# Squared lengths reloaded during the projection, the shift made and stored with the bound, and the first unit's keys loaded in that stage

## Chip, core and metric

One NeuronCore of a Trainium2 chip runs the whole program. The metric is the device time of one execution in microseconds. In a list of DMAs, "128x3327" is 128 rows of 3327 elements on the on-chip side, one row for each memory partition. Every element here is a 4-byte float.

## Reference, cut to what matters

Four graph layers run over N = 3327 nodes with 128 features; each adds its output to x and normalizes the rows. Only layer 1 matters here, a multi-head attention whose reshape makes 128 "batches" with 8-wide heads:

```python
q = (x @ Wq.T).reshape(d, n, h)          # d = 128 batches, n = 3327, h = 8
k = (x @ Wk.T).reshape(d, n, h)
v = (x @ Wv.T).reshape(d, n, h)
a = jnp.einsum('dnh,dmh->dnm', q, k) * scale
a = a + spatial_encoding + edge_encoding  # both are adj
a = jax.nn.softmax(a, axis=2)
out = jnp.einsum('dnm,dmh->dnh', a, v)
```

The kernel subtracts a shift from every row of scores before the exponential. The shift comes from a bound: the length of a query times the greatest length of a key of its batch.

## The kernel before, in words

Stages follow one another; every stage is a block of code for each engine, and a barrier of all engines stands between blocks.

- **Adjacency and first layer** (`adjacency_phase`, `first_phase`). The adjacency is turned and written to DRAM as `adj_t`, with some blocks also as `factors` (exponentials). The transposed x is left in `proj.x_t` and `proj.x_two`. At the very start SyncE (SP) loads x itself: 25 blocks of 128 rows in one DMA (line 226), and the last block, 127 rows of 512 bytes, in another (line 229).
- **Projection** (`projection_phase`, lines 479 to 613). 26 units, queries and keys in turn. For a unit TensorE makes two blocks of 1024 columns, ScalarE copies them rounded (line 579) and squares them (line 582), VectorE makes the rest of the rounding (line 612) and sums the squares (line 613). SP stores the parts, 2 MB (line 527, to `q_parts` or `k_parts`), and the squared lengths, 128 KB (line 530, to `q_norms` or `k_norms`). Three buffers carry the parts (`PART_BUFS`): ScalarE and VectorE start unit u only when both stores of unit u - 3 have landed (the semaphores `stored[b]`). After every fourth unit the values `v_ext` are made and stored too (lines 538 and 540).
- **Bound** (`bound_phase`, lines 741 to 794). SP loads all squared lengths back, 128 batches by 3327, in two DMAs (lines 757 and 758), then issues the 26 adjacency blocks of the first chunk (line 851, `AdjRing.load`). VectorE takes the greatest key length (line 769) and multiplies, ScalarE takes the root, VectorE makes `top`, the shift. GpSimd (POOL) sets the key tiles to one and reduces over the partitions, and VectorE writes a flag that says whether the bound suffices.
- **Row maximum** (`row_max_phase`) runs only when the flag says so; with these inputs it does not run.
- **Shift** (`shift_phase`, lines 797 to 820). VectorE splits `top` into two rounded parts (lines 817 and 819), and SP stores each, 1.66 MB, to `q_shift` and waits until both have landed.
- **Attention** (`attention_phase`, from line 860). Units in pairs: 32 units of four batches in the first chunk, then 3 times 128 units of one batch. For each unit SP loads keys, queries and shift rows into one of two buffers (`load`, lines 957 to 971: for each of four shares two key DMAs of 16 rows, four query DMAs of 8 rows and one shift DMA of 2 rows), and the values (`load_v`). SP's order at the start is: unit 0, unit 1, the 13 large adjacency blocks of the next chunk (lines 1013 and 1014), then a loop that loads unit d + 2 once unit d is scored (line 1028).

SP's queue is one list that it works through in order: a DMA is issued when all before it have been issued and its waits have passed. The stores that set the order of the projection are these:

```python
sp.wait_ge(rested, 2 * u + 2)     # then the 2 MB of parts, line 527
sp.wait_ge(normed, 2 * u + 2)     # then the squared lengths, line 530
```

Of the kernel before, what the change touches and what calls it, by code (L numbers as in the profile page):

```python
# [12 lines left out]
F32R = mybir.dt.float32r  # L13
# [40 lines left out]
SHARE = WIDTH // 4  # L54
DVE_SLOTS = 2
# [3 lines left out]
FINISH_AT = 9  # L59

# [123 lines left out]
def adjacency_phase(nc, keep, x_in, w0, b0, b2, att_src, att_dst, adj, adj_t, o_rows, layer, proj):  # L184
# [294 lines left out]
def projection_phase(nc, keep, proj, parts_of, norms_of, v_ext):  # L479
# [3 lines left out]
    with ExitStack() as stack:  # L483
# [38 lines left out]
        def _(sp):  # L522
            for u in range(units):
# [18 lines left out]
            for b in range(PART_BUFS):  # L542
                sp.wait_ge(stored[b], len(range(b, units, PART_BUFS)) * 2 * LOAD)
# [94 lines left out]
def row_max_phase(nc, keep, adj, k_parts, q_parts, top, k_rows):  # L638

    k_of, q_of = by_batch(k_parts), by_batch(q_parts)  # L640
    with ExitStack() as stack:
        mem = Memory(nc, stack)
        nat = mem.sb("max_nat", [P, NP])
# [8 lines left out]
        topped, top_turned, top_copied = mem.sems("max_topped", 2), mem.sem("max_top_turned"), mem.sem("max_top_copied")  # L652
        ps = keep.ps
# [7 lines left out]
        def _(sp):  # L661
            sp.wait_ge(padded, 1)
            with sp.Fori(0, BLOCKS) as i:
# [8 lines left out]
                with sp.Fori(0, pairs) as t:  # L672
                    for b in range(2):
                        d = 2 * t + b
                        sp.wait_ge(topped[b], i * pairs + t)
                        load_k(sp, k_tile[b], 0, k_of[d], loaded[b])
                        load_q(sp, q_tile[b], 0, P, q_of[d, :, bass.ds(i * P, P)], loaded[b])

# [17 lines left out]
        @block.gpsimd  # L696
        def _(pool):
            nc.gpsimd.memset(nat[:, N:NP], 0.0).then_inc(padded, 1)
# [9 lines left out]
        def _(dve):  # L708
# [29 lines left out]
            v.memset(top[:, N:NP], 0.0)  # L738


def bound_phase(nc, keep, q_norms, k_norms, top, flag, ring, k_tile):

    with ExitStack() as stack:
        mem = Memory(nc, stack)
        q_len, k_len = mem.sb("b_q_len", [P, N]), mem.sb("b_k_len", [P, N])
        k_top, small = mem.sb("b_k_top", [P, 1]), mem.sb("b_small", [P, 2])
        most, all_most = mem.sb("b_most", [P, 2]), mem.sb("b_all_most", [P, 2])
        k_loaded, q_loaded = mem.sem("b_k_loaded"), mem.sem("b_q_loaded")  # L750
        squared, rooted = mem.sem("b_squared"), mem.sem("b_rooted")
# [3 lines left out]
        @block.sync  # L755
        def _(sp):
            sp.dma_start(k_len[:, :], k_norms[0:BATCHES * N].rearrange("(d n) -> d n", n=N)).then_inc(k_loaded, LOAD)
            sp.dma_start(q_len[:, :], q_norms[0:BATCHES * N].rearrange("(d n) -> d n", n=N)).then_inc(q_loaded, LOAD)
            for part in range(len(ADJ_PARTS)):
                ring.load(sp, 0, part, True)  # L760

        @block.vector
        def _(dve):
            v = nc.vector
            link = Chain(dve, chain)
            v.memset(top[:, N:NP], 0.0)
            v.reduce_max(most[:, 1:2], keep.absmax[:, :], AX.X).then_inc(mosts, 1)
            dve.wait_ge(k_loaded, LOAD)
            link(v.reduce_max(k_top[:, :], k_len[:, :], AX.X))
            dve.wait_ge(q_loaded, LOAD)  # L770
            v.tensor_scalar(q_len[:, :], q_len[:, :], k_top[:, 0:1], None, ALU.mult).then_inc(squared, 1)
            dve.wait_ge(rooted, 1)

            v.reduce_max(most[:, 0:1], q_len[:, :], AX.X).then_inc(mosts, 1)
            link(v.tensor_scalar(top[:, 0:N], q_len[:, :], ROUND, HIGH / SCALE, ALU.mult, ALU.subtract))
            link(v.tensor_scalar(top[:, 0:N], top[:, 0:N], 0.0, None, ALU.max))
            dve.wait_ge(most_known, 1)
            link(v.tensor_scalar(small[:, 0:1], all_most[:, 0:1], BOUND / (SCALE * ROUND), None, ALU.is_le))
            link(v.tensor_scalar(small[:, 1:2], all_most[:, 1:2], ADJ_BOUND, None, ALU.is_le))
# [3 lines left out]
        @block.scalar  # L783
        def _(act):
            act.wait_ge(squared, 1)
            nc.scalar.activation(q_len[:, :], q_len[:, :], ACT.Sqrt).then_inc(rooted, 1)

        @block.gpsimd
        def _(pool):
            for b in range(2):  # L790
                nc.gpsimd.memset(k_tile[b][:, :], 1.0)  # L791
                nc.gpsimd.memset(ring.keys[b], 1.0)
            pool.wait_ge(mosts, 2)
# [3 lines left out]
def shift_phase(nc, keep, top, q_shift):  # L797


    with ExitStack() as stack:  # L800
        mem = Memory(nc, stack)
        part = [mem.sb(f"s_part{s}", [P, NP]) for s in range(SPLITS)]
        rounded, rested, stored = mem.sem("s_rounded"), mem.sem("s_rested"), mem.sem("s_stored")
        block = stack.enter_context(nc.Block())

        @block.sync
        def _(sp):
            sp.wait_ge(rounded, 1)
            sp.dma_start(q_shift[0], part[0][:, :]).then_inc(stored, LOAD)
            sp.wait_ge(rested, 1)  # L810
            sp.dma_start(q_shift[1], part[1][:, :]).then_inc(stored, LOAD)
            sp.wait_ge(stored, SPLITS * LOAD)

        @block.vector
        def _(dve):
            v = nc.vector
            v.tensor_scalar(part[0][:, :].bitcast(F32R), top[:, :], -1.0, None, ALU.mult).then_inc(rounded, 1)
            dve.wait_ge(rounded, 1)
            v.scalar_tensor_tensor(out=part[1][:, :].bitcast(F32R), in0=top[:, :], scalar=-1.0,
                                   in1=part[0][:, :].bitcast(F32R), op0=ALU.mult, op1=ALU.subtract).then_inc(rested, 1)  # L820
# [7 lines left out]
class AdjRing:  # L828
# [4 lines left out]
    def __init__(self, mem, adj_t, factors):  # L833
        self.adj_t, self.factors = adj_t, factors
        self.tile = mem.sb("adj_ring", [P, ADJ_SLOTS * WIDTH])
        self.loaded = mem.sems("adj_ring_loaded", len(ADJ_PARTS))
        self.part_of = [n for n, (begin, end) in enumerate(ADJ_PARTS) for _ in range(begin, end)]
        self.keys = [self.tile[:, WIDTH * at:WIDTH * at + NP] for at in KEYS_AT]
# [21 lines left out]
def attention_phase(nc, keep, ring, k_tile, pool_blocks, k_parts, q_parts, q_shift, v_ext, o_rows):  # L860
    k_of, q_of = by_batch(k_parts), by_batch(q_parts)

# [3 lines left out]
    shift_of = q_shift.rearrange("s d n -> d s n")  # L866
# [39 lines left out]
    with ExitStack() as stack:  # L906
        mem = Memory(nc, stack)
        q_tile = [mem.sb(f"{name}q{b}", [P, WIDTH // 2]) for b in range(2)]
# [4 lines left out]
        loaded = [mem.sems(f"{name}loaded{b}_", 2) for b in range(2)]  # L913
# [7 lines left out]
        halves_of_rows = ((LOWER, BANK), (0, 0))  # L921
        keys = [(k_tile[b], ring.keys[b]) for b in range(2)]
# [33 lines left out]
        def _(sp):  # L956
            def load(c, d, b):
                at, half = CHUNKS[c][0] * P, WIDTH // 2
                for (row, bank), sem in zip(halves_of_rows, loaded[b]):
                    if many(c) == 1:  # L960
                        first = at + (half if bank else 0)
                        given = [(d, k_tile[b], q_tile[b][:, :], slice(first, first + half))]
                    else:
# [780 lines left out]
```

## Time and profile before

| | us |
|---|---|
| median of 3 runs | 11097.77 (11095.53 to 11099.23) |
| the profiled execution | 11102.6 |
| its span | 11100.5 |
| projection's stores, first to last issue | 417 to 655 |
| bound and shift stages | 662.7 to about 700.5 |
| first score matmul of the attention | 722.41 |

The profiled execution took 2.1 us more than its span and 4.8 us more than the median. Times in the trace count from the start of the span. A timeline row gives the start, the duration, the engine and line, what was done (out<-in), and in brackets how long the engine had been idle and what ended that. "SPq" is a DMA being issued by SP; its duration is the time SP spent on issuing it. The DMA share is the mean busy share of 16 DMA engines; it can read a few per cent above 1 when they are full.

### The profile page before, as it was taken

The page shows a single profiled execution, that of the slowest core. Times are in us where ns is not written, and L with a number is a line of the kernel's source. Part 1 is how long each engine was busy: PE and PEld are TensorE (multiplying, and loading weights), DVE is VectorE, ACT ScalarE, POOL GpSimd, SP SyncE. Part 2 cuts the span into 40 slices and gives each one's busy share as a digit, 9 for nine tenths or more (in the row PEclk, how much of TensorE's full clock was granted, in tenths as well). Part 3 has the DMA queues.
Part 4 walks back from the last instruction along what each step waited for, and adds up shares of the span by engine and source line. Part 5 has one row for each costly group of instructions (what it writes and reads, how often), then busy time and mean ns, then how long its engine had stood idle before and what let it go on. Part 6 is the DMA issues. An engine that isn't in the chain of part 4 may idle for free. (4 is left out here: it accounts for less than half of the span.)

```text
span 11100.5 us, 306999 instructions
## 1 busy us (share of the span) xinstructions
PE 10004.4 (90%) x115286; PEld 4524.1 (41%) x115286; DVE 9838.4 (89%) x9022; ACT 10281.2 (93%) x7161; POOL 7990.3 (72%) x3346
## 2 busy tenths in 40 slices
PE   6859989999999999899999999998999999999988
PEld 5525543333333333333333333333333333333383
DVE  7469989999999999899999999998999999999958
ACT  3559999999999999899999999999999999999916
POOL 0038878888888888788888888887888888888800
PEclk7979999999999999999999999999999999999999
DMA  9987753333333333433333333334333333333264
GB/s 386 319 225 101 100 85 48 49 50 50 50 49 48 48 50 50 93 48 49 50 50 50 49 48 48 50 50 94 49 47 50 50 50 49 49 48 48 46 208 177
DMA packets 426842, 902.84 MB, mean 81 GB/s; under 512 B 86887, under 2 KB 349038, under 8 KB 379790
## 3 DMA queue, kind: packets, MB, share of 16 engines
q1 hardware_dynamic: 426732, 901.33, 40.3%
q8 instruction: 74, 1.21, 0.0%
q14 instruction: 36, 0.29, 0.0%
HBM read 745.35 MB, written 155.64 MB: 81 GB/s over the span
## 5 line engine op out<-in xcount | busy, mean ns | idle before, releaser
L1198 DVE SCALAR_TENSOR_TENSOR a_probs<-ps,adj_ring 128x1024 f32<-128x1024 f32 x7488 | 8858.6, 1221 | 786.4 <-PE ps L1086 635.1
L1172 POOL TENSOR_TENSOR a_pool_probs<-a_pool_probs,adj_ring 128x1024 f32<-128x1024 f32 x3328 | 7974.0, 2396 | 1895.6 <-ACT a_pool_probs L1156 1856.6
L1159 ACT ACTIVATE a_probs<-a_probs 128x2048 f32<-128x2048 f32 (+1 forms) x3328 | 8701.5, 2615 | 52.2 <-DVE a_probs L1198 52.0
L1156 ACT ACTIVATE a_pool_probs<-ps 128x1024 f32<-128x1024 f32 x3328 | 5010.2, 1505 | 49.9 <-PE ps L1086 49.9
L1086 PE MATMUL ps<-a_q,a_k 34*128 34x512 f32 (+1 forms) x21632 | 4094.9, 446 | 816.4 <-ACT a_pool_probs L1156 614.7
L1106 PE MATMUL ps<-a_probs,a_v 128*9 128x256 f32 x59904 | 3859.7, 380 | 0.0
L1086 PEld LDWEIGHTS ps<-a_q,a_k 34*128 34x128 f32 x21632 | 1795.3, 185 | 3490.5 <-ACT a_pool_probs L1156 1632.5
L1106 PEld LDWEIGHTS ps<-a_probs,a_v 128*9 128x9 f32 x59904 | 1579.3, 91 | 1601.8 <-issue 201.3
L1106 PE MATMUL ps<-a_pool_probs,a_v 128*9 128x256 f32 x26624 | 2068.2, 382 | 1.5 <-POOL a_pool_probs L1172 1.5
L1106 PEld LDWEIGHTS ps<-a_pool_probs,a_v 128*9 128x9 f32 x26624 | 395.5, 88 | 973.9 <-issue 937.4
L597 POOL MEMSET v_rows<- 128x512 f32 x2 | 1.9, 1038 | 405.5 <-POOLq L90 405.5
L1086 PE MATMUL ps<-a_q,adj_ring 34*128 34x256 f32 x1664 | 221.3, 279 | 0.0
L1616 POOL MEMSET e_nat<- 128x1 f32 x3 | 0.2, 99 | 300.2 <-POOLq L90 300.2
L1183 DVE COPY a_o<-ps 128x256 f32<-128x256 f32 x417 | 177.1, 425 | 30.0 <-PE ps L1106 5.2
L292 ACT ACTIVATE tr<-ps 128x1664 f32<-128x1664 f32 x52 | 78.4, 1555 | 131.2 <-DMA adj_t<-tr 114.9
L279 PE MATMUL ps<-ident,nat 128*128 128x128 f32 x676 | 120.7, 360 | 81.1 <-ACT tr L292 77.1
L791 POOL MEMSET a_k<- 128x3328 f32 x2 | 5.7, 2872 | 253.8 <-POOLq L90 253.8
L411 PE MATMUL ps<-g0z,g0tile 128*128 128x128 f32 x1352 | 156.1, 278 | 13.5 <-DMA g0tile<-adj_t 13.5
L411 PEld LDWEIGHTS ps<-g0z,g0tile 128*128 128x128 f32 x1352 | 154.7, 195 | 13.7 <-DMA g0tile<-adj_t 13.7
L1086 PEld LDWEIGHTS ps<-a_q,adj_ring 34*128 34x128 f32 x1664 | 160.1, 189 | 0.0
L1579 PE MATMUL ps<-e_both,e_h 128*128 128x512 f32 (+2 forms) x364 | 152.1, 569 | 7.1 <-DVE e_both L1639 7.1
L1434 PE MATMUL ps<-g2z,g2tile 128*128 128x128 f32 x1352 | 155.0, 277 | 1.3 <-PEq L90 1.3
(174 smaller groups left out, 2187.5 us busy)
## 6 DMA issues: line engine op xcount, KB each, us to landing
a_k<-k_parts SPq DMA_DIRECT2D x1664, 208.0 KB
a_q<-q_parts SPq DMA_DIRECT2D x3072, 16.0 KB
a_v<-v_ext SPq DMA_DIRECT2D x384, 117.0 KB, 2.1
adj_t<-tr SPq DMA_DIRECT2D x26, 1664.0 KB, 20.6
g0tile<-adj_t SPq DMA_DIRECT2D x26, 1664.0 KB, 9.7
g2tile<-adj_t SPq DMA_DIRECT2D x26, 1664.0 KB
nat<-in_adj SPq DMA_DIRECT2D x25, 1663.5 KB, 19.0
e_nat<-in_adj SPq DMA_DIRECT2D x25, 1663.5 KB, 7.0
```

The source lines that it names most:

```text
L279: ins = nc.tensor.transpose(ps[:, col:col + P], nat[b][:, P * j:P * (j + 1)], keep.ident[:, :])
L292: nc.scalar.activation(tr[b][:, HALF * P * h:HALF * P * (h + 1)], ps[:, half * h:half * h + HALF * P], ACT.Copy).then_inc(copied[h], 1)
L411: ins = nc.tensor.matmul(acc[i % ACC_BUFS], layer.tile[b][:, j, :], z[:, j, :], start=j == 0, stop=j == BLOCKS - 1)
L1086: ins = nc.tensor.matmul(ps[:, at:at + half], keys[b][n][row:row + SCORE_ROWS, P * j:P * (j + 1)].bitcast(F32R), q_tile[b][row:row + SCORE ...
L1106: ins = nc.tensor.matmul(acc[b][32 * g:32 * g + VG, :], v_tile[b][0:rows_of[j], 3 - g if several else 0, j, :], p[:, SHARE * g:SHARE * (g ...
L1156: nc.scalar.activation(probs(k), score(j), ACT.Exp, scale=SCALE).then_inc(scores_exped, 1)
L1159: nc.scalar.activation(sums_of(k), sums_of(k), ACT.Exp, scale=2.0).then_inc(sums_exped, 1)
L1172: nc.gpsimd.tensor_tensor(beside(c, probs(k)), beside(c, probs(k)), adj_of(c, j), ALU.mult).then_inc(multiplied, 1)
L1183: v.tensor_copy(o_tile[b][:, :], acc[b]).then_inc(acc_read, 1)
L1198: v.scalar_tensor_tensor(out=beside(c, probs(k)), in0=beside(c, score(j)), scalar=SCALE / 2, in1=adj_of(c, j), op0=ALU.mult, op1=ALU.add). ...
L1434: ins = nc.tensor.matmul(acc[i % ACC_BUFS], second.tile[b][:, j, :], second.z[:, j, :], start=j == 0, stop=j == BLOCKS - 1)
L1579: ins = nc.tensor.matmul(ps[:, at:to], h[0:rows, i, :], both[i % 2][0:rows, at:to], start=begin and to < NP, stop=end, skip_group_check=True)
```

## The change

The squared lengths are loaded back during the projection, in four steps of two DMAs (`load_norms`, behind units 9, 15 and 20 and at the end), into the two tiles that later hold keys. The steps take batches 0 to 28, 29 to 58, 59 to 87 and 88 to 127, so 29, 30, 29 and 40 rows. The bound stage makes both parts of the shift itself, in halves of the columns, with a ReLU on ScalarE in place of two operations on VectorE, and SP stores them there; `shift_phase` is gone. SP also loads unit 0's keys and queries in the bound stage, between the second and the third part of the adjacency. The attention waits for the stored shift (`shift_stored`) and then loads unit 0's four shift rows. In each later unit the four shift loads come behind all key and query loads. The tiles `shift0`, `shift1` and `top` live in the bound stage, one of four adjacency buffers shares memory with `x_two`, and the class `AdjRing` becomes `Ahead`.

```diff
+NORMS_AT = (9, 15, 20)
+NORM_LOADS = 2 * (len(NORMS_AT) + 1)
...
-        nat = [mem.sb(f"nat{b}", [P, NP]) for b in range(NAT_BUFS)]
+        nat = [mem.sb(f"nat{b}", [P, NP]) for b in range(NAT_BUFS - 1)]
+        nat.append(proj.x_two.rearrange("p t k r -> p (t k r)"))
...
+            def load_norms(u):
+
+                for b in range(PART_BUFS):
+                    sp.wait_ge(stored[b], len(range(b, u + 1, PART_BUFS)) * 2 * LOAD)
+                first, end = given[0], min(BATCHES, (u + 1) // 2 * rows * P // N)
+                given[0] = end
+                for to, of in zip(lengths, norms_of):
+                    sp.dma_start(to[first:end, 0:N], of[first * N:end * N].rearrange("(d n) -> d n", n=N)
+                                 ).then_inc(norms_loaded, LOAD)
...
-            for b in range(PART_BUFS):
-                sp.wait_ge(stored[b], len(range(b, units, PART_BUFS)) * 2 * LOAD)
+                if u in NORMS_AT:
+                    load_norms(u - PART_BUFS)
+            load_norms(units - 1)
...
-            sp.dma_start(k_len[:, :], k_norms[0:BATCHES * N].rearrange("(d n) -> d n", n=N)).then_inc(k_loaded, LOAD)
-            sp.dma_start(q_len[:, :], q_norms[0:BATCHES * N].rearrange("(d n) -> d n", n=N)).then_inc(q_loaded, LOAD)
-            for part in range(len(ADJ_PARTS)):
-                ring.load(sp, 0, part, True)
+            for part in range(2):
+                ahead.load(sp, 0, part, True)
+            sp.wait_ge(cleared, 2)
+            ahead.load_keys(sp, 0, 0, 0)
+            sp.wait_ge(rounded, 3)
+            sp.dma_start(q_shift[0], parts[0][:, :]).then_inc(ahead.shift_stored, LOAD)
+            sp.wait_ge(rested, 3)
+            sp.dma_start(q_shift[1], parts[1][:, :]).then_inc(ahead.shift_stored, LOAD)
+            for part in range(2, len(ADJ_PARTS)):
+                ahead.load(sp, 0, part, True)
...
+            dve.wait_ge(norms_loaded, NORM_LOADS * LOAD)
+            v.reduce_max(k_top[:, :], k_len[:, 0:N], AX.X).then_inc(k_topped, 1)
...
+            for n, h in enumerate(cols):
+                dve.wait_ge(topped, n + 1)
+                v.tensor_scalar(parts[0][:, h].bitcast(F32R), parts[1][:, h], -1.0, None, ALU.mult).then_inc(rounded, 1)
...
+                nc.scalar.activation(parts[1][:, h], top[:, h], ACT.Relu, bias=high[:, 0:1], scale=ROUND).then_inc(topped, 1)
...
+            nc.gpsimd.memset(ahead.keys[0][1], 1.0).then_inc(cleared, 1)
+            pool.wait_ge(k_topped, 1)
+            nc.gpsimd.memset(k_tile[0][:, :], 1.0).then_inc(cleared, 1)
...
+            def load(c, d, b):
+                ring.load_keys(sp, c, d, b)
+                ring.load_shift(sp, c, d, b)
...
-            for b in range(2):
-                load(0, b, b)
-                load_v(0, v_of_unit(0, b), b)
+            sp.wait_ge(ring.shift_stored, SPLITS * LOAD)
+            ring.load_shift(sp, 0, 0, 0)
+            load_v(0, v_of_unit(0, 0), 0)
+            load(0, 1, 1)
+            load_v(0, v_of_unit(0, 1), 1)
```

Where instructions move, SP's list shows it at two places. The first is in the projection, from the squared lengths of unit 20 to the values behind unit 23. Before:

```order
L530 DMA q_norms<-qk_norm 128x256
L527 DMA k_parts<-qk_parts 128x16x256
L530 DMA k_norms<-qk_norm 128x256
L527 DMA q_parts<-qk_parts 128x16x256
L530 DMA q_norms<-qk_norm 128x256
```

Now:

```order
L546 DMA q_norms<-qk_norm 128x256
L536 DMA a_k<-q_norms 29x3327
L536 DMA a_k<-k_norms 29x3327
L543 DMA k_parts<-qk_parts 128x16x256
L546 DMA k_norms<-qk_norm 128x256
```

Two loads of 29 rows stand between the lengths of unit 20 and the parts of unit 21; the same pair stands behind unit 9, and 30 and 40 rows behind unit 15 and at the end. The second place is SP's list from the bound stage to the attention. Before (the rows of the row maximum are left out by starting again at the shift):

```order
L800 UNCONDITIONAL_BRANCH
L1714 COMPARE_AND_BRANCH
L955 UNCONDITIONAL_BRANCH
L625 DMA a_k<-k_parts 16x3328 x2
L632 DMA a_q<-q_parts 8x256 x4
L970 DMA a_q<-q_shift 2x256
```

Now, in the bound stage itself:

```order
L909 DMA adj_ring<-adj_t 128x2x128 x3
L642 DMA a_k<-k_parts 16x3328 x2
L649 DMA a_q<-q_parts 8x256 x4
L642 DMA adj_ring<-k_parts 16x3328 x2
L649 DMA a_q<-q_parts 8x256 x4
L642 DMA a_k<-k_parts 16x3328 x2
L649 DMA a_q<-q_parts 8x256 x4
L642 DMA adj_ring<-k_parts 16x3328 x2
L649 DMA a_q<-q_parts 8x256 x4
L796 DMA q_shift<-shift 128x3328
L798 DMA q_shift<-shift 128x3328
L909 DMA adj_ring<-factors 128x2x128
```

The 24 key and query loads of unit 0 have moved ahead of the shift's stores, and half of the adjacency has moved behind them.

## Rows read from the trace of the kernel before

**Rows 1.** The page, busy time and share of each engine.

```profile
PE 10004.4 (90%) x115286; PEld 4524.1 (41%) x115286; DVE 9838.4 (89%) x9022; ACT 10281.2 (93%) x7161; POOL 7990.3 (72%) x3346
```

**Rows 2.** Stretches from the projection's end: start:end, length, busy times, PEclk, DMA share, GB/s.

```profile
655.00:662.00 7.00, 0.00 (x0) 0.00 (x0) 0.00 (x0) 0.00 (x0) 0.00 (x0) 0.50 0.63 224
662.00:685.00 23.00, 0.00 (x0) 0.00 (x0) 11.79 (x7) 2.98 (x1) 13.21 (x5) 0.50 0.99 296
685.00:691.00 6.00, 0.00 (x0) 0.00 (x0) 3.72 (x6) 0.00 (x0) 0.00 (x0) 0.50 0.03 8
691.00:700.50 9.50, 0.00 (x0) 0.00 (x0) 3.74 (x2) 0.00 (x0) 0.00 (x0) 0.50 0.85 359
700.50:704.50 4.00, 0.00 (x0) 0.00 (x0) 0.01 (x1) 1.49 (x2) 0.00 (x0) 0.50 0.03 8
704.50:722.40 17.90, 0.00 (x0) 0.02 (x1) 0.91 (x1) 0.00 (x0) 0.00 (x0) 0.50 1.04 152
```

**Rows 3.** DMA queues, 410 to 655 us: packets, MB, share of 16 engines.

```profile
q1 hardware_dynamic: 58316, 75.69, 97.1%
```

**Rows 4.** Waits, 470 to 655 us: total, times, longest.

```profile
ACT qk_parts L579 <- DMA q_norms<-qk_norm: 35.4, 4, 11.4
```

**Rows 5.** Two stretches of the projection, columns as in rows 2.

```profile
570.00:580.00 10.00, 0.00 (x0) 0.00 (x0) 1.94 (x2) 4.01 (x5) 0.00 (x0) 0.55 0.84 281
610.00:620.00 10.00, 0.00 (x0) 0.00 (x0) 1.36 (x2) 2.55 (x3) 0.00 (x0) 0.60 0.83 282
```

**Rows 6.** Timeline, PE, at the program's start: the wait for x.

```profile
12.12 5.78 PE L261 MATMUL ps<-ident,x 128*128 128x128 f32 x26 [12.12 <-DMA x<-in_x]
```

**Rows 7.** DMA from 8.4 to 11.9 us in 40 slices: busy tenths, GB/s.

```profile
DMA  4320000000001479500012299011191901122189
GB/s 105 88 70 18 23 18 23 23 23 18 23 23 35 117 234 281 141 24 23 18 53 70 59 199 193 29 29 41 53 193 41 181 29 59 47 59 64 59 211 334
```

**Rows 8.** DMA issues, 0 to 14 us: the load of 127 rows.

```profile
x<-in_x SPq DMA_DIRECT2D x1, 63.5 KB
```

**Rows 9.** DMA from 60 to 200 us, the adjacency stage, all 16 engines full.

```profile
DMA packets 5020, 59.38 MB, mean 424 GB/s; under 512 B 559, under 2 KB 559, under 8 KB 559
```

**Rows 10.** Timeline, SP: issues from the projection's end into the attention.

```profile
654.18 1.16 SPq L540 DMA_DIRECT2D v_ext<-v_rows  x1
...
662.73 0.33 SPq L757 DMA_DIRECT2D b_k_len<-k_norms  x1
...
681.04 1.50 SPq L851 DMA_DIRECT2D adj_ring<-adj_t  x3
...
703.88 0.81 SPq L625 DMA_DIRECT2D a_k<-k_parts  x2
...
714.38 0.23 SPq L970 DMA_DIRECT2D a_q<-q_shift  x1
...
749.93 5.84 SPq L851 DMA_DIRECT2D adj_ring<-adj_t  x3
```

**Rows 11.** Timeline, POOL and VectorE, bound and shift stages.

```profile
668.35 2.87 POOL L791 MEMSET a_k<- 128x3328 f32 x1
669.75 3.62 DVE L769 TENSOR_REDUCE b_k_top<-b_k_len 128x1 f32<-128x3327 f32 x1 [6.77 <-DMA b_k_len<-k_norms]
...
689.22 1.89 DVE L817 TENSOR_SCALAR s_part<-top 128x3328 fp32r<-128x3328 f32 x1 [2.14 <-issue]
...
691.15 3.62 DVE L819 SCALAR_TENSOR_TENSOR s_part<-top,s_part 128x3328 fp32r<-128x3328 f32 x1
```

**Rows 12.** Timeline, PE: the first scores of unit 0 and of unit 2.

```profile
722.41 0.58 PE L1086 MATMUL ps<-a_q,a_k 34*128 34x256 f32 x2 [75.49 <-DMA a_q<-q_shift]
...
774.77 0.58 PE L1086 MATMUL ps<-a_q,a_k 34*128 34x256 f32 x2 [5.33 <-DMA a_q<-q_shift]
```

**Rows 13.** Waits, SP, 700 to 10500 us: the largest.

```profile
SPq L994 <- PE ps L1086: 4691.3, 409, 12.6
```

More of the change, by code:

```diff
@@ L635, with row_max_phase @@
 K_LOADS, Q_LOADS = SPLITS, KROWS // HEADS
-def row_max_phase(nc, keep, adj, k_parts, q_parts, top, k_rows):
+def row_max_phase(nc, keep, adj, k_parts, q_parts, top, parts, ahead, q_shift):
+    k_rows, nat = ahead.keys[1], parts[0]
     k_of, q_of = by_batch(k_parts), by_batch(q_parts)
@@ L677, in _ @@
                         load_q(sp, q_tile[b], 0, P, q_of[d, :, bass.ds(i * P, P)], loaded[b])
+            sp.wait_ge(rounded, 1)
+            sp.dma_start(q_shift[0], parts[0][:, :]).then_inc(stored, LOAD)
+            sp.wait_ge(rested, 1)
+            sp.dma_start(q_shift[1], parts[1][:, :]).then_inc(stored, LOAD)
+            sp.wait_ge(stored, SPLITS * LOAD)
         @block.tensor
@@ L777, in _ @@
+            for n, h in enumerate(cols):
+                dve.wait_ge(rounded, n + 2)
+                v.scalar_tensor_tensor(out=parts[1][:, h].bitcast(F32R), in0=parts[1][:, h], scalar=-1.0,
+                                       in1=parts[0][:, h].bitcast(F32R), op0=ALU.mult, op1=ALU.subtract
+                                       ).then_inc(rested, 1)
             dve.wait_ge(most_known, 1)
-            link(v.tensor_scalar(small[:, 0:1], all_most[:, 0:1], BOUND / (SCALE * ROUND), None, ALU.is_le))
@@ L907, in attention_phase @@
         mem = Memory(nc, stack)
-        q_tile = [mem.sb(f"{name}q{b}", [P, WIDTH // 2]) for b in range(2)]
+        q_tile, loaded, keys = ring.q_tile, ring.keys_loaded, ring.keys
         v_tile = [mem.sb(f"{name}v{b}", [P, 4, BLOCKS, VG]) for b in range(2)]
@@ L957, in load @@
             def load(c, d, b):
[L958 to L963, printed above, removed]
-                        given = [(4 * d + (2 if bank else 0) + n, keys[b][n], q_tile[b][:, SHARE * n:SHARE * (n + 1)],
-                                  slice(at, at + SHARE)) for n in range(2)]
-                    for batch, k_to, q_to, cols in given:
-                        width = cols.stop - cols.start
-                        load_k(sp, k_to, row, k_of[batch], sem)
-                        load_q(sp, q_to, row, width, q_of[batch, :, cols], sem)
-                        sp.dma_start(q_to[row + KROWS:row + SCORE_ROWS, 0:width], shift_of[batch, :, cols]
-                                     ).then_inc(sem, LOAD)
+                ring.load_keys(sp, c, d, b)
+                ring.load_shift(sp, c, d, b)
             def v_of_unit(c, d):
@@ L1083, in scores @@
                 for n in range(1 + several):
-                    for row, bank in halves_of_rows:
-                        at = place + bank + half * n
+                    for row, upper in HALVES:
+                        at = place + BANK * upper + half * n
                         ins = nc.tensor.matmul(ps[:, at:at + half],
@@ new lines, in program @@
+            with ExitStack() as begin:
+                proj = Projection(Memory(nc, begin))
+                with ExitStack() as layer:
+                    first = Layer(Memory(nc, layer), "g0")
+                    adjacency_phase(nc, keep, x, w0, b0, b2, att_src, att_dst, adj, adj_t, o_rows, first, proj)
+                    first_phase(nc, keep, adj_t, factors, (wq, wk, wv), first, proj)
+                projection_phase(nc, keep, proj, (q_parts, k_parts), (q_norms, k_norms), v_ext,
+                                 (k_tile[1], k_tile[0]), norms_loaded)
@@ new lines, in program @@
+            ahead = Ahead(mem, k_tile, adj_t, factors, k_parts, q_parts, q_shift)
+            flag = mem.sb("flag", [P, 1], mybir.dt.int32)
+            bound_stack = heads.enter_context(ExitStack())
+            mem = Memory(nc, bound_stack)
+            parts = [mem.sb(f"shift{s}", [P, NP]) for s in range(SPLITS)]
+            top = mem.sb("top", [P, NP])
+            bound_phase(nc, keep, k_tile, norms_loaded, parts, top, flag, ahead, q_shift)
+            bounded = nc.values_load(flag[0:1, 0:1], min_val=0, max_val=1)
```

147 lines of the change are left out of this document (73 added, 74 removed).

## The prediction, made before the changed kernel was run

> **What bounds the kernel now.** I began with the page's busy line: ScalarE is busy for 93% of the span, TensorE for 90%, VectorE for 89% [rows 1]. That is nearly all attention, which the change touches only through the order of its loads. There SP spends 4691 us waiting for scores before it may load the next unit [rows 13], so four shift loads that come later in a unit cost 0. The change has to be judged on the stretch from 410 to 775 us, stage by stage.
>
> *Projection, 410 to 655 us.* The queue of SP's DMAs keeps the 16 engines busy for 97.1% of 245 us while it moves 75.69 MB, 309 GB/s [rows 3]. ScalarE waits in four places, 35.4 us in all, for a store of three units back [rows 4]. So the end of this stage is set by transfers, and whatever is put into that queue moves the end unless it fits into idle time. There is little: the share falls to 0.83 or 0.84 in some stretches of 10 us [rows 5], and over the stage 2.9% of 245 us is 7.1 us.
>
> *Projection's end to the first units.* The windows show transfers in bursts with gaps [rows 2]: the lengths and the adjacency for 23 us at a share of 0.99, a gap of 6 us, the shift's stores for 9.5 us, a gap of 4 us, unit 0's loads for 17.9 us at a share of 1.04. SP issues the first key load at 703.88 and unit 0's last shift row at 714.38 [rows 10], which lands for the first score at 722.41 [rows 12]. The first score is not the end of it: unit 2's first score, at 774.77, still waits 5.33 us for its loads [rows 12], and SP is at the next chunk's adjacency until 755.77 [rows 10]. The start of the attention goes at the pace of SP and its queue. An earlier SP is worth time, an earlier first score alone is not.
>
> **The change, part by part.**
>
> *The loads during the projection.* Each of the pairs of 29 rows is two DMAs of 29 x 13,308 B = 386 KB. Were they spread over all engines, the 88 rows loaded before the end, twice, would be 2.34 MB, and at 309 GB/s 7.6 us. But the trace has a load with a like number of rows: the last 127 rows of x, 63.5 KB [rows 8]. While it runs alone, the DMA line reads a busy share of 0 tenths and 18 to 23 GB/s [rows 7], and x is ready for TensorE only at 12.12 us [rows 6]. All 16 engines together make 424 GB/s on long rows, 26.5 each [rows 9]. So the 127 rows ran on about one engine. 127 can't be cut into equal parts, and neither can 29. I take it that a load of 29 rows runs on one engine: 386 KB at 26.5 GB/s are 14.6 us, at 22 GB/s 17.5. Four of them are 58 to 70 us. I take 60, near the first, since these rows are long, as those of rows 9 (59.38 MB in 5020 packets), while x's are of 512 bytes.
>
> The Trainium skill, on the page "DMA: Bandwidth & Descriptors", section "Why a DMA increments its semaphore by 16 and not by 1", states that a DMA uses the largest number of engines up to 16 that divides the slowest dimension of both sides: 1 for 127 partitions, and so 1 for 29, 15 for 30 and 10 for 40. For 127 rows this trace agrees, with its 18 to 23 GB/s; for 29, 30 and 40 no run here shows it yet. By this rule the sum stands as it is below; by the rate of 16 engines it would have 7.6 in place of 62.
>
> On one engine, such a pair can't hide beside the stores: every store of 128 rows needs that engine too, behind the pair in the same queue, and the next unit but two waits for the whole store. That engine is as busy as the rest, 97.1%, so its added work is added to the stage, less the idle time it can fill. The 30 rows can be cut into 15 pairs of rows: 2 x 2 x 13,308 B for an engine, 2.0 us at 26.5 GB/s. Together +62, less the idle time: between 0 and 7.1 us, I take 5, as the first pair comes only after unit 9, where four tenths of the stage are over. **+57**, between +53 and +72. SP's issuing of eight DMAs at 0.33 us [rows 10] lies in its waits for the parts, and its new waits for `stored` ask for stores that ScalarE has already waited for, so both cost 0; behind the last pair the wait is the one that was there before.
>
> *The stretch behind it, on the old clock.* The values' store is issued at 654.18 and takes 1.16 us to issue [rows 10]; by the windows it has landed at about 661.7, and 662.73 is the first issue of the bound stage. Now there follow: the 40 rows, on 10 engines 4 rows each, 2 x 53 KB at 26.5 GB/s, 4 us; half of the adjacency, 5.7 us (the adjacency was half of the 6.8 MB that the 23 us moved, the lengths the other half); a gap before the keys, 2 us, worked out below; unit 0's keys and queries, 17.9 us; the shift's stores, 9.5; the other half of the adjacency, 5.7. That is 661.7 + 4 + 5.7 + 2 + 17.9 + 9.5 + 5.7 = 706.5 for the end of the transfers. SP has issued the last some 3 us earlier and needs 3.4 to 5.5 us for barrier, flag and branch (700.5 to 703.88 is 3.4, with the landing that SP waited for up to 2 more), so it stands in the attention at about 708, issues four shift loads at 0.23 us [rows 10] and is at the values at 709, where it was at 714.6. That is 5.6 us earlier. The queue in front of it is also emptier: the last shift load took 8.0 us from 714.38 to 722.41. So the gain is 5.6 to 13.6 us, with the longer barrier not under 3. I take **-9**. The first score would come at about 711 on the old clock, 11 us earlier, and unit 2's wait would grow from 5.3 to 7 or 8.
>
> *What hides under that queue.* POOL's clearing of the first key tile, 2.87 us [rows 11], now waits for the key maximum, and SP waits for it with the keys, the stores and half the adjacency queued behind. The maximum can start at about 666: 666 + 3.6 + 2.9 is 672.5, while the first half of the adjacency has passed at 671.4. With an issue behind it that is the gap of 2 us. VectorE's chain from the greatest key length, 669.75, to the second part of the shift, 691.15 + 3.62 [rows 11], lasted 25.0 us, so from 666 it ends at 691 at the latest, and the keys' transfers at 691.3: cost 0. It is in fact shorter, as ScalarE takes an operation over and halves overlap. Were that cover gone (keys that take half as long), the stores would come some 9 us later and the other half of the adjacency with them. The tile shared with `x_two` takes no work: 0.
>
> *Sum.* 11102.6 + 57 - 9 = 11150.6 for an execution like the profiled one. That one stands 4.8 above the median of the runs, so I predict 11145.8, **11146**. With the ends, +53 - 13.6 and +72 - 3, this case runs from 11137 to 11167.
>
> **The rivals.**
>
> *The loads are spread.* Then they cost 7.6 less 5 of idle time, and with -9 the sum is -6.4: 11091. For it speaks that no 29-row load is in the trace, and that the 128-row loads run at a share of 0.99. Against it stands the load of 127 rows. Chance 0.11; a tenth of that would be faster than 0.2%.
>
> *The stores slip past.* The busy share of an engine holds its waits for memory. If pairs and stores overlap in these, half of the 62 could vanish: +31 - 5 - 9 = +17, 11115. Against it: at full share the engines made 309 GB/s on stores, and rows 7 show one engine alone no faster than 23 GB/s. Chance 0.05.
>
> *Any number of rows that 16 does not divide goes to one engine.* Then the 30 rows take 30 us and the 40 take 40, in place of 2 and 4: 64 more, 11210. No row of the trace shows a load of 30 or 40 rows. Chance 0.02.
>
> *The handover wins* (the other side). Place: the start of the attention. If the loads are spread and fit wholly into idle time, the handover could give all gaps, 2.6 + 5.8 + 1.4 + 3.9 = 13.7 us (the windows' lengths times what is missing of the share), and the 9.5 us that the 3.41 MB of lengths took at 359 GB/s. That is 23.2 us: 11074.6, just over 0.2% faster. It decides only if unit 2's first score comes by about 751 and the projection ends no later than 655. Two things must hold for which the 127 rows and the 5.33 us wait give no support: 0.02.
>
> **How the numbers follow.** 0.2% is 22 us, about what a measurement of this kernel can tell from no change. The first case has the chance 0.80 and is slower, as is the third rival: 0.82. Within 0.2% lie nine tenths of the first rival and the second: 0.15. Faster are the last rival and the rest of the first: 0.03. The range reaches down past the half-hidden case to 11112 and up a little past the first case's own end, to 11170, as one engine's rate on long rows has no row of its own. It leaves out the spread loads, the third rival and the last, 0.15 together.
>
> **What would show it.** Right: behind the stores of units 9 and 20 two stretches of some 25 us in which the DMA share falls to about 0.1 or less and the rate to 20 to 27 GB/s; ScalarE's waits for stored lengths grow by about 55 us; the bound stage begins near 720 in place of 662.7; SP's first shift load of the attention comes about 45 us after that; the first score comes near 768. The step on the loads is wrong if each 29-row pair lands in about 3 us and the bound stage begins near 665; that on the handover is wrong if SP enters the attention more than 52 us after the bound stage begins, for instance held behind the keys by `cleared`.

## The result and the profile after

The change makes the kernel slower: 11145.23 us, the median of 6 runs (11141.12 to 11149.77), against 11098.7 us of 6 runs of the kernel before (11095.53 to 11107.98). The ratio is 1.0040, with a 95% interval of 1.0029 to 1.0050. The forecast was 11146, and the cause forecast for it is in the trace; two of its terms were off by some 6 us each and cancelled. The profiled execution took 11147.08 us with a span of 11145.3; its span is 44.8 us longer than that of before.

The windows of the changed kernel, columns as in [rows 2], show where the time went:

```profile
498.00:505.00 7.00, 5.96 (x8) 2.10 (x8) 4.29 (x3) 5.11 (x5) 0.00 (x0) 0.63 0.97 339
505.00:529.00 24.00, 11.46 (x25) 4.23 (x24) 5.99 (x4) 7.07 (x8) 0.00 (x0) 0.82 0.07 30
529.00:640.00 111.00, 60.15 (x112) 22.57 (x112) 59.56 (x40) 54.39 (x56) 0.00 (x0) 0.78 0.96 297
646.00:668.00 22.00, 12.97 (x24) 4.88 (x24) 3.58 (x3) 7.38 (x8) 0.00 (x0) 0.81 0.06 27
668.00:703.00 35.00, 9.78 (x20) 4.79 (x20) 11.93 (x8) 12.33 (x16) 0.00 (x0) 0.60 1.00 336
712.00:726.00 14.00, 0.00 (x0) 0.00 (x0) 6.05 (x3) 0.00 (x0) 4.97 (x2) 0.50 0.80 150
```

Look at the last two columns. Twice, for 24 and for 22 us, the DMA share is 0.07 and 0.06 and the rate 30 and 27 GB/s. A share of 1/16 is 0.0625, that of one engine. The trace's records of single transfers agree: the first pair is 58 rows of 13,308 bytes one behind the other, 0.50 us each, 28.8 us in all. The timeline of SP (start, time spent on issuing, line, what is moved) says what stands ahead of each stretch:

```profile
495.01 1.05 SPq L536 DMA_DIRECT2D a_k<-q_norms  x1
496.10 1.16 SPq L536 DMA_DIRECT2D a_k<-k_norms  x1
497.31 1.08 SPq L543 DMA_DIRECT2D q_parts<-qk_parts  x1
498.44 31.29 SPq L546 DMA_DIRECT2D q_norms<-qk_norm  x1
...
636.52 0.24 SPq L536 DMA_DIRECT2D a_k<-q_norms  x1
636.80 0.36 SPq L536 DMA_DIRECT2D a_k<-k_norms  x1
637.21 0.41 SPq L543 DMA_DIRECT2D k_parts<-qk_parts  x1
637.66 30.47 SPq L546 DMA_DIRECT2D k_norms<-qk_norm  x1
...
702.17 1.47 SPq L556 DMA_DIRECT2D v_ext<-v_rows  x1
707.33 0.30 SPq L536 DMA_DIRECT2D a_k<-q_norms  x1
707.67 1.04 SPq L536 DMA_DIRECT2D a_k<-k_norms  x1
...
726.51 0.80 SPq L642 DMA_DIRECT2D a_k<-k_parts  x2
...
736.91 0.38 SPq L796 DMA_DIRECT2D q_shift<-shift  x1
...
759.29 1.22 SPq L895 DMA_DIRECT2D a_q<-q_shift  x4
...
793.72 5.37 SPq L909 DMA_DIRECT2D adj_ring<-adj_t  x3
```

Both times it is the pair of 29 rows, and SP then spends 31.29 and 30.47 us on issuing one small store. The pair of 30 rows, behind unit 15, leaves no such stretch: 529 to 640 us stands at a share of 0.96. ScalarE's waits for stored lengths (line, what is waited for: us in all, times, longest) come to 85.2 us from 470 to 730 us. Before, they were the 35.4 us of [rows 4] and 1.1 us in the row shown first here, so they grew by 48.7:

```profile
ACT qk_parts L579 <- DMA k_norms<-qk_norm: 1.1, 1, 1.1
```

```profile
ACT qk_parts L596 <- DMA q_norms<-qk_norm: 65.6, 6, 22.1
ACT qk_parts L596 <- DMA k_norms<-qk_norm: 19.6, 2, 17.7
```

The first scores of unit 0 and of unit 2 on TensorE answer to [rows 12], and VectorE's key maximum and POOL's clearing to [rows 11]:

```profile
761.91 0.58 PE L1128 MATMUL ps<-a_q,a_k 34*128 34x256 f32 x2 [73.33 <-DMA a_q<-q_shift]
819.57 0.58 PE L1128 MATMUL ps<-a_q,a_k 34*128 34x256 f32 x2 [11.20 <-DMA a_q<-q_shift]
```

```profile
719.93 3.62 DVE L811 TENSOR_REDUCE b_k_top<-a_k 128x1 f32<-128x3327 f32 x1 [7.91 <-DMA a_k<-k_norms]
```

```profile
723.61 2.87 POOL L847 MEMSET a_k<- 128x3328 f32 x1 [9.03 <-DVE b_k_top L811]
```

With these the 44.8 us divide without a rest. "Projection" is from the first store of parts to the last issue of `v_ext`; "handover" from there to unit 2's first score:

| us | before | changed | difference |
|---|---|---|---|
| start to the first store of parts | 417.23 | 414.51 | -2.7 |
| projection | 236.95 | 287.66 | +50.7 |
| handover | 120.59 | 117.40 | -3.2 |
| unit 2's first score to the end | 10325.7 | 10325.7 | 0.0 |

The first line is scatter of the earlier stages: in the runs below it lies between 415.9 and 420.4. Nothing measurable changed behind unit 2: in the runs below in which it waits, the last line lies between 10321.2 and 10327.6, so that the two are equal to 0.1 us is chance.

### The profile page after: what moved, and what is told of

Same layout as the page of the kernel before. It is cut to its first block and busy times, and to the rows that moved or that the text cites. A ratio compares the mean times of both kernels' runs of the same rounds, so it can differ in the third digit from the quotient of the medians.

```text
span 11145.3 us, 306985 instructions
## 1 busy us (share of the span) xinstructions
PE 10009.4 (90%) x115286; PEld 4527.1 (41%) x115286; DVE 9835.9 (88%) x9027; ACT 10280.2 (92%) x7164; POOL 8003.3 (72%) x3346
## 5 line engine op out<-in xcount | busy, mean ns | idle before, releaser
L1201 ACT ACTIVATE a_probs<-a_probs 128x2048 f32<-128x2048 f32 (+1 forms) x3328 | 8696.3, 2613 | 50.7 <-DVE a_probs L1240 50.4
L629 DVE TENSOR_TENSOR qk_parts<-ps,qk_parts 128x1024 fp32r<-128x1024 f32 x52 | 63.5, 1221 | 127.8 <-ACT qk_square L599 127.8
L573 PE MATMUL ps<-wqkv_t,qkv_x_two 128*128 128x512 f32 x208 | 104.3, 639 | 60.9 <-DVE qk_parts L629 58.5
```

Source lines behind the costliest of these rows:

```text
L573: ins = nc.tensor.matmul(slot(n)[:, c:c + BANK], proj.x_two[:, u // 2, odd, :], w_t[:, u % 2, c // P:(c + BANK) // P, :].rearrange("p h c ...
L629: v.tensor_tensor(part(b, 1, odd), by_head(slot(n)), part(b, 0, odd), ALU.subtract).then_inc(rested, 1)
L1201: nc.scalar.activation(sums_of(k), sums_of(k), ACT.Exp, scale=2.0).then_inc(sums_exped, 1)
```

## The experiments

Each run was timed in turn with the kernel before, whose median stands beside it. Projection and handover are from one profile each. A dash: unit 2 did not wait for loads, so its first score has no row of its own to read the handover from.

| run | projection | handover | median us | before, us | ratio, 95% interval |
|---|---|---|---|---|---|
| rows28 | 238.4 | 113.3 | 11093.6 | 11101.1 | 0.9996 (0.9987 to 1.0005) |
| one_29 | 266.7 | 113.3 | 11126.9 | 11101.1 | 1.0023 (1.0014 to 1.0032) |
| rows34 | 248.8 | 114.7 | 11107.2 | 11101.1 | 1.0007 (0.9998 to 1.0016) |
| spare29 | 287.0 | 121.6 | 11152.0 | 11101.1 | 1.0046 (1.0033 to 1.0060) |
| second_29 | 266.3 | 113.6 | 11122.5 | 11099.8 | 1.0018 (1.0009 to 1.0027) |
| at_end | 236.2 | 114.1 | 11097.0 | 11099.8 | 0.9995 (0.9986 to 1.0004) |
| order | 242.0 | 114.3 | 11097.1 | 11099.8 | 0.9995 (0.9986 to 1.0004) |
| keys_late | 242.1 | 128.5 | 11106.1 | 11099.8 | 1.0007 (0.9998 to 1.0016) |
| rows16 | 239.4 | 115.4 | 11098.0 | 11101.3 | 0.9998 (0.9989 to 1.0007) |
| next_later | 238.1 | - | 11084.9 | 11101.3 | 0.9986 (0.9977 to 0.9995) |
| end_next | 236.7 | - | 11084.1 | 11097.9 | 0.9988 (0.9979 to 0.9997) |
| before_next | 231.5 | - | 11094.1 | 11097.9 | 0.9996 (0.9987 to 1.0005) |

Four of these have the same projection code (rows28, order, keys_late, next_later): 238.1 to 242.1. Four have no loads during the projection (at_end, end_next, before_next and the kernel before): 231.5 to 237.0, 235.3 in the mean. So a projection from a single profile is good to some 3 us either way. The mean of the first four is 240.2: the loads of 28, 30 and 30 rows cost the projection some 5 us, little more than this scatter.

### Is it the number of rows?

rows28, one row less in the first step:

```diff
+NORM_ENDS = (28, 58, 88, 128)
...
-                first, end = given[0], min(BATCHES, (u + 1) // 2 * rows * P // N)
+                first, end = given[0], next(e for e in NORM_ENDS if e > given[0])
```

> Only the row counts of the four steps change, from 29, 30, 29 and 40 to 28, 30, 30 and 40. Theory (a load runs on as many engines, up to 16, as cut its rows into equal parts, and its time on the fullest engine is added to the projection): 14, 15, 15 and 10 engines, 2 to 4 us a pair in place of two pairs of 28.6 us. The projection (first store of parts to last issue of values, 287.7 us with the change, 237.0 before) falls to 237 to 243, no stretch at a DMA share under 0.1, and the time is 11097, between 11091 and 11103. Rival (any load put among the stores holds SP and the stores up, whatever its rows): one row less changes nothing, 11140 to 11150.

The row counts 28, 30, 30 and 40 take the projection back to 238.4 and the time to 11093.6, 51.6 below the change; against the kernel before it is the same within the interval. The stretch that stood at 0.07 now reads:

```profile
505.00:529.00 24.00, 20.04 (x41) 7.22 (x41) 14.99 (x11) 16.95 (x17) 0.00 (x0) 0.96 1.03 319
```

A load among the stores does not hold them up as such; 29 rows do. The rival is out.

spare29, the kernel before with nothing but the loads of 29, 30 and 29 rows:

```diff
+                if u in NORMS_AT:
+                    load_norms(u - PART_BUFS)
...
+            sp.wait_ge(spare_loaded, 2 * len(NORMS_AT) * LOAD)
```

> The kernel before, with only loads of 29, 30 and 29 rows added at the change's places, into two tiles that nobody reads; the rest as it was. Theory: the projection grows by 46 to 53 us, the time is that of before plus 46 to 53. Rival (a good part of the loss lies in the other parts of the change): less than 35 us.

The projection grows to 287.0, as with the whole change, and the time by 50.9. These loads alone give the whole loss; the other parts of the change have no share in it.

rows34, steps of 24, 34, 30 and 40 rows:

```diff
-NORM_ENDS = (28, 58, 88, 128)
+NORM_ENDS = (24, 58, 88, 128)
```

> Steps of 24, 34, 30 and 40 rows. 34 is 2 times 17. Theory: the 34 rows run on two engines, 17 rows x 2 x 13,308 B = 452 KB each at 27 GB/s = 16.8 us, with a stretch of 10 to 15 us at a share near 0.12 and 54 GB/s behind unit 15; the time is that of steps of 28, 30, 30 and 40 rows plus 10 to 15 us. Rival (only an odd or prime number goes to few engines, even ones are spread): the same as with 28, 30, 30 and 40 rows, within 4 us.

It cost 13.6 us over rows28, and its projection 10.4. The DMA line behind the 34 rows stands at two engines' share, 2/16 = 0.125, and at twice the rate of one:

```profile
574.00:584.00 10.00, 0.00 (x0) 0.00 (x0) 0.00 (x0) 0.00 (x0) 0.00 (x0) 0.50 0.13 52
```

So it is not odd or prime numbers as such that are dear: what counts in these runs is into how many equal parts, up to 16, the rows can be cut. This is the rule that the prediction took from the Trainium skill, page "DMA: Bandwidth & Descriptors", section "Why a DMA increments its semaphore by 16 and not by 1"; the traces now agree for 29 rows (one engine, 27 GB/s) and 34 rows (two, 52 GB/s).

one_29 and second_29 keep one prime pair each, the first and the second:

```diff
-NORM_ENDS = (28, 58, 88, 128)
+NORM_ENDS = (29, 56, 88, 128)  # one_29
+NORM_ENDS = (27, 59, 88, 128)  # second_29
```

> Steps of 29, 27, 32 and 40 rows: one prime number of rows instead of two (27 can be cut into 9, 32 into 16). Theory: one stretch at a share of 0.06 remains, behind unit 9; half of the 50.7 us goes, time 11121, between 11114 and 11127. Rival (the loads hold up the stores whatever their rows): 11140 to 11150.

> Steps of 27, 32, 29 and 40 rows: only the pair behind unit 20 is prime. Theory (each pair adds its own time, less what the stores behind it can catch up): the projection is 259 to 261 us, 238.4 as with 28, 30, 30 and 40 rows plus the 21 us by which the two prime pairs together (287.7) exceed the first alone (266.7); the time is 11093.6 + 21, between 11110 and 11120. Rival (the second pair was cheaper only because the first had gone before it): + 28, 11120 to 11128.

one_29 came to 11126.9 us, just inside its range. The expectation for second_29 missed: 11122.5 us lies in the range of its rival. In the projection each pair alone costs 28 us over rows28, and about 26 over the mean of the four like projections, 240.2, near the 28.6 us that 772 KB take at 27 GB/s. Both together cost 47.5 over that mean, not 52.6. The gap is 5 us by the profiles and 10 by the medians (33.3 and 28.8 against 51.6).

It looks as if the second pair were cheaper when the first has gone before, as the rival said. SP's issues do not bear this out. The table gives how many us later than in the kernel before SP issues a store, both counted from the first store of parts:

| store | changed | one_29 | second_29 | rows28 |
|---|---|---|---|---|
| parts of unit 9 | 0.1 | 0.3 | 0.4 | 0.5 |
| parts of unit 15 | 26.1 | 26.4 | 4.4 | 6.7 |
| parts of unit 20 | 29.6 | 31.1 | 6.6 | 5.8 |
| parts of unit 23 | 52.3 | 31.7 | 30.6 | 3.5 |
| last values | 50.7 | 29.7 | 29.3 | 1.4 |

The first pair adds 26 us, with the second behind it or without. The second adds 23 in the change (29.6 to 52.3) and 24 in second_29 (6.6 to 30.6). So each costs about the same alone as with the other; the two costs taken over rows28 add up to too much because rows28, without a 29-row pair, catches up most of what its own loads cost (6.7 down to 1.4). Each lag is from one profile. Why the second pair adds less than the first stays open.

### What the parts of the handover are worth

at_end, all lengths in one step behind the last unit:

```diff
-NORMS_AT = (9, 15, 20)
+NORMS_AT = ()
```

> The change with all 128 rows of lengths loaded in one step of two DMAs behind the last unit (16 engines), none during the projection. Theory (the even loads fill idle time of the queue during the projection and are worth that much): the 3.41 MB at the end take 9.5 us in place of 3 to 4 for 40 rows; the projection is 237, the time from its last issue to unit 2's first score 119 to 120 in place of 113.3, the time 11093.6 + 5 to + 7 less the 1.4 that the projection is shorter: 11097 to 11100, about that of before. Rival (the reload is worth nothing, the rest of the bound stage hides it or the projection pays it all): 11092 to 11095.

The handover is 114.1 against 113.3, where the theory asked for 119 to 120. The median is 3.4 us higher than that of rows28 and so lies at the low end of the theory's range, but that is within the intervals of both: a gain from the reload can't be measured, and by the handover the rival stands. The projection is 2.2 us shorter without the early loads. Why the handover gains nothing from them shows in VectorE's key maximum, in rows28 and in at_end:

```profile
672.70 3.62 DVE L812 TENSOR_REDUCE b_k_top<-a_k 128x1 f32<-128x3327 f32 x1 [7.90 <-DMA a_k<-k_norms]
```

```profile
673.26 3.62 DVE L811 TENSOR_REDUCE b_k_top<-a_k 128x1 f32<-128x3327 f32 x1 [8.28 <-DMA a_k<-k_norms]
```

The last lengths were issued at 660.40 and at 660.91. In both kernels the maximum starts 12.3 us after that, whether 40 rows are loaded then or 128. (In the other profiles with 40 rows it starts after 11.7 to 13.2 us.) The windows differ in rate and not in share; first rows28, then at_end:

```profile
664.00:672.00 8.00, 0.00 (x0) 0.00 (x0) 0.24 (x4) 0.00 (x0) 2.87 (x1) 0.50 0.99 148
```

```profile
664.00:672.00 8.00, 0.00 (x0) 0.00 (x0) 0.24 (x4) 0.00 (x0) 2.87 (x1) 0.50 0.99 392
```

My next guess was that ten engines are too few for the 40 rows. rows16 loads 16, 32, 32 and 48 rows, each on 16 engines:

```diff
-NORM_ENDS = (28, 58, 88, 128)
+NORM_ENDS = (16, 48, 80, 128)
```

> Steps of 16, 32, 32 and 48 rows, all on 16 engines. With 28, 30, 30 and 40 rows the key maximum began 12.3 us after the last lengths were issued (660.40 to 672.70) and between 664 and 672 us the engines moved only 109 to 169 GB/s at full share, while all 128 rows at once moved at 426. Theory (the 40 rows on ten engines, with the adjacency beside them, delay the bound stage): 48 rows on 16 engines land 4 to 8 us after their issue, the maximum begins 4 us or more earlier against it, unit 2's first score comes 3 to 6 us earlier after the projection's last issue (113.3 with 40 rows), the time is 11088 to 11092. Rival (lengths behind the last stores land about 12 us after their issue, however many engines carry them, and the keys take as long): within 1 us for the maximum, within 2 us for unit 2, time 11092 to 11098.

The guess fell. The last issue is at 660.75, the maximum begins at 673.07, 12.3 us later again, and the rate from 664 to 672 us is no better than with ten engines:

```profile
664.00:672.00 8.00, 0.00 (x0) 0.00 (x0) 0.24 (x4) 0.00 (x0) 2.87 (x1) 0.50 0.98 143
```

The trace's records of single transfers show that the engines were busy longer with each row, not idle. A row of 13,308 bytes takes 0.50 us in the pairs of 29 rows, but on average 1.00 us in the last 40 rows of rows28, 1.22 us in the 48 of rows16 and 0.55 us in the 128 of at_end. From the start of the first row to the end of the last these steps take 10.7, 10.5 and 11.2 us.

What the three may have in common is on the receiving side. The Trainium skill, page "SBUF — State Buffer", section "Door 1: The DMA port swizzle", says that the rate depends on how many of 16 ports the partitions of a transfer reach, with eight partitions to a port, for example 88 to 91 and 120 to 123 on the same one. By its table partitions 88 to 127, 80 to 127 and 0 to 127 all put eight rows on their fullest port; at the 27.2 GB/s that the page "Advanced Engine Details and Errata", section "DMA Bandwidth Details", gives for a port, an estimate for 2 x 8 x 13,308 B is 7.8 us for all three. The runs agree in so far as the three delays are equal and the rows of the last 40 and 48 take longer. Whether it is the ports was not tried: no run put the last lengths on other partitions.

keys_late, unit 0's keys and queries back in the attention (on top of rows28):

```diff
-            sp.wait_ge(cleared, 2)
-            ahead.load_keys(sp, 0, 0, 0)
...
-            ring.load_shift(sp, 0, 0, 0)
+            load(0, 0, 0)
```

> Steps of 28, 30, 30 and 40 rows, and unit 0's keys and queries loaded in the attention again; the bound stage only loads the adjacency and stores the shift. Theory (the early keys fill the queue while the shift is made, and SP reaches unit 1 and the next chunk's adjacency earlier by it): from the projection's last issue to unit 2's first score 118 to 121 us in place of 113.3, the time 11099 to 11102. Rival (the early keys only move the first score; unit 2 is set by what comes behind): unit 2's first score within 2 us of 113.3, the time 11092 to 11096.

The handover grows by 15.2 us to 128.5, at least twice what I expected, and the median by 12.5 to 11106.1. Both lie above the theory's ranges, in its direction. In place of the keys nothing moves while the shift is made; keys_late first, then rows28 in the same stretch:

```profile
680.00:696.00 16.00, 0.00 (x0) 0.00 (x0) 15.68 (x7) 6.32 (x4) 9.76 (x4) 0.50 0.05 12
```

```profile
680.00:696.00 16.00, 0.00 (x0) 0.00 (x0) 13.65 (x13) 6.32 (x4) 6.94 (x3) 0.50 1.02 170
```

Half of the adjacency still waits behind the shift's stores in keys_late, so this is the price of the hole and not of the keys alone. With half of the adjacency behind the stores, the early keys are what makes the handover shorter than before.

order puts each shift load behind its own queries again, in all units but unit 0 (on top of rows28):

```diff
-                ring.load_keys(sp, c, d, b)
-                ring.load_shift(sp, c, d, b)
+                for (row, half), sem in zip(HALVES, loaded[b]):
+                    for batch, k_to, q_to, cols in ring.shares(c, d, b, half):
...
+                        sp.dma_start(q_to[row + KROWS:row + SCORE_ROWS, 0:width], ring.shift_of[batch, :, cols]
```

> Steps of 28, 30, 30 and 40 rows, and the shift row of each share loaded right behind the share's queries again, in all units but unit 0. Theory (a load is late only at unit 2, where SP comes from the next chunk's adjacency): unit 2's first score waits some 3 us less (4 instead of 7), the rest of the attention is the same, the time 11090 to 11093. Rival (the order counts in all 416 later units, or nowhere): over 10 us either way, or unit 2's wait unchanged within 1 us.

Unit 2's first score still waits 7.28 us (7.08 in rows28), and the time is the same within the interval. No effect of the place of the shift loads can be measured; the theory missed, its rival's second half held.

### A version that beats both

In all these kernels unit 2 waits while SP issues 13 blocks of the next chunk's adjacency. next_later (on top of rows28) issues them in two pieces behind the loads of units 3 and 5:

```diff
-            for part in range(2):
-                next_part(0, part)
...
+                stretches = [(0, 1), (1, 2), (2, turns)] if not c else [(0, turns)]
+                for n, (first_turn, turns_end) in enumerate(stretches):
+                  if n:
+                    next_part(0, n - 1)
+                  with sp.Fori(first_turn, turns_end) as t:
```

> Steps of 28, 30, 30 and 40 rows, and the first two parts of the next chunk's adjacency issued behind the loads of units 3 and 5 in place of ahead of unit 2. Theory (unit 2 is late because SP stands at these 13 blocks for 25 us): unit 2's first score no longer waits for its loads (7.1 us with 28 rows, 11.2 in the change), it comes 46 to 48 us after the first (53.7 before the edit), no later unit waits, the time is 11093.6 - 5 to - 7: 11086 to 11090. Rival (the same 13 blocks stall units 4 and 6 as long): PE waits there for 5 us or more in all, the time 11092 to 11096.

11084.9 us, 0.9986 of the kernel before, with the interval below 1; it is 1 us better than the range expected. Unit 2's first score comes 47.2 us after the first, as expected. TensorE's waits from 725 to 1100 us, first rows28, then next_later, show that the wait is gone and that no other has come in its place:

```profile
PE ps L1129 <- ACT a_pool_probs L1199: 21.1, 30, 0.7
PE ps L1129 <- DMA a_q<-q_shift: 7.1, 1, 7.1
```

```profile
PE ps L1132 <- ACT a_pool_probs L1202: 22.8, 32, 0.7
PE ps L1132 <- DVE a_probs L1244: 0.5, 3, 0.2
```

end_next makes the same edit to at_end, before_next to the kernel before:

> The change with all 128 rows of lengths loaded behind the last unit, and the first two parts of the next chunk's adjacency issued behind the loads of units 3 and 5. Theory (the reload during the projection is worth nothing, the late blocks are): unit 2 waits for no load, the time is that of the steps of 28, 30, 30 and 40 rows with the later blocks, 11084.9, within 5 us: 11080 to 11090. Rival (the reload helps once unit 2 no longer waits for SP): 11090 to 11095.

> The kernel before with only the first two parts of the next chunk's adjacency issued behind the loads of units 3 and 5. Theory (SP at these blocks made unit 2 wait in the kernel before too, 5.3 us, so the start of the attention is SP's there as well): unit 2 no longer waits, the time is that of before less 4 to 7 us. Rival (in the kernel before the wait is that of the last loads' landing and stays): before within 2 us.

end_next is as fast, 11084.1, without the reload during the projection: that part can be left out. before_next gives 3.9 us less than before, in the direction expected, but its interval holds 1. The version to keep is therefore the change without its early lengths and with the later blocks, 13.9 us under the kernel before, 0.9988 (0.9979 to 0.9997).

## Why the prediction was right

**The bound.** The step from "the end of the projection is set by transfers" to "what is put into that queue moves the end" held: 50.7 us went in there, and nothing measurable moved in the attention behind unit 2.

**The loads of 29 rows.** Right in mechanism and nearly in size. The 127 rows of [rows 7] were the evidence, and 29 rows behave like them: 27 GB/s, 28.6 us a pair. I had taken 60 us for four loads and 2 for the 30 rows; by the measured rate it is 57.2. The loss itself, and spare29 with these loads alone, rule out the rivals "spread" and "the handover wins" (there would have been none) and "slip past" (it would have been half). rows28 rules out "any number of rows that 16 does not divide": its 28, 30 and 40 rows cost no such time.

**The idle time.** This term was mis-sized, and its ground was wrong. "Over the stage 2.9% of 245 us is 7.1 us" counts from 410 us, but the first store is issued only at 417.23. Until then the queue moves nothing, and from then on its mean share is 1.00, so the share shows no idle time that a load could fill (kernel before, columns as in [rows 2]):

```profile
410.00:417.23 7.23, 6.27 (x14) 2.31 (x12) 4.23 (x4) 5.83 (x7) 0.00 (x0) 0.96 0.00 0
417.23:655.00 237.77, 155.38 (x304) 57.61 (x304) 150.75 (x101) 148.61 (x154) 0.00 (x0) 0.87 1.00 319
```

The stage took up part of the loads all the same: 57.2 + 2 less the 50.7 measured is 8.5, and 6.8 if the loss is counted from the mean of the four projections without early loads (287.7 - 235.3 = 52.4). That this lies near the 5 taken off is luck. What took it up is not shown. A share near 1 is not the highest rate: behind the second stretch the queue ran at 336 GB/s at a share of 1.00, where the whole stage before made 319. For 35 us that gives back 35 x (336/319 - 1) = 1.9 us, at most a part.

**The handover.** I took -9, with no less than -3; it gave -3.2 in the profiled execution and -5.2 to -7.3 in the seven runs with the change's bound stage and unit 2 behind the 13 blocks. The step that failed is "the 40 rows, on 10 engines, ... 4 us", and with it "the maximum can start at about 666". The lengths of the last step landed 12.3 us after their issue. So the maximum came 17.8 us after the values' store (719.93 - 702.17) where it came 15.6 before (669.75 - 654.18), not 12, and the keys, which wait for `cleared`, were issued at 726.51, 24.3 us after that store in place of some 19. The term of 4 us was mis-sized by the rate: the ten engines were taken at 26.5 GB/s each, 0.50 us a row, and in the change the rows took 0.91 us. The 5 us do not come off the gain one for one: rows28 has the same delay (679.28 - 654.72 = 24.6) and gains 7.3. The wait for `cleared`, costed at 2 us, shows as the window at a share of 0.80 from 712 to 726. Unit 2 waited 11.20 us, not 7 to 8; in the seven runs it was 5.1 to 9.8, and on the whole the gain is smaller where it waits longer. Why it differs so from run to run is not shown. The sign named for a wrong handover, more than 52 us from the bound stage's first issue to SP's shift loads, did not come: they were 47.6 us apart (711.72 to 759.29), so that sign was set too wide.

**The sum.** +50.7 and -3.2 make +47.5, where +57 and -9 made +48. That the prediction was right to a microsecond is luck: the two errors, about 6 us each, cancelled. The scatter of the start, -2.7, is the rest.

**What cost nothing as said:** the order of the shift loads in later units (run order). For the shared tile, the new waits for `stored` and SP's issuing of the eight loads no run stands alone; in rows28, which has all three, they cost too little together to be seen.

## What to carry to other kernels

Look at the row count of every DMA, not only at its bytes: 29 rows moved at 27 GB/s and 34 at 52, while steps of 28, 30 and 30 rows cost some 5 us in all. In this full queue a load on one engine stopped the stores behind it; the sign is a DMA share of 1/16 and an issue that takes 30 us. Count idle time only from the first transfer of a stage. And before loads are moved out of a gap, ask what the gap's end waits for: here 40 rows landed no earlier than 128.

## What was not expected of the hardware

A pair of loads of 40 rows, one of 48 and one of 128, each queued behind the same stores, all let VectorE start 12.3 us after the last issue. The first two moved at 148 and 143 GB/s at a full share, the third at 392. A full DMA share says that the engines are occupied and not that they move much. The kernel before had such a stretch too: unit 0's loads ran at 152 GB/s at a share of 1.04 [rows 2].
